# Register loads one FFN unit ahead, a sum moved to VectorE, and setup work spread over the units

### Which function is being tuned?

```python
x = x + 0.5 * ffn(layernorm(x))
x = x + attention(layernorm(x))          # 16 heads of 16, causal
x = x + 0.5 * ffn(layernorm(x))

def ffn(x):                              # 4 experts, 2 chosen per token, all sizes 256
    scores = x @ gate_W + gate_b
    top, idx = top_k(scores, 2)
    w = softmax(top)
    def expert(e):
        h = relu(layernorm(x @ W1[e] + b1[e]) * g1[e] + be1[e])
        return layernorm(h @ W2[e] + b2[e]) * g2[e] + be2[e]
    return sum(w * expert(idx)) + x
```

### What was edited?

On TensorE and VectorE the four registers of unit `n+1` are loaded during iteration `n`, one load at a time between other instructions: on VectorE behind each of the two `hl` instructions and behind each half of `u`, on TensorE behind each quarter of the transposes. In the first iteration both engines load the registers of units 0 and 1, eight loads. The first of the two sums into `acc` goes from GpSimd to VectorE, behind yn. The low part of `wqkv` is cut into three pieces of 512 columns, so that with `wo` there are four pieces, one in each of iterations 4 to 7, still on GpSimd. The eight fills of the key buffers go from GpSimd to ScalarE, one in each of iterations 10 to 17.

```diff
         def experts(eng, k, s):
-            return [[eng.value_load(table[k][0:1, m, 2 * s + b:2 * s + b + 1], min_val=0, max_val=NEXP - 1)
-                     for m in range(2)] for b in range(2)]
+            return [[expert(eng, k, s, b, m) for m in range(2)] for b in range(2)]
+
+        def expert(eng, k, s, b, m):
+            return eng.value_load(table[k][0:1, m, 2 * s + b:2 * s + b + 1], min_val=0, max_val=NEXP - 1)
 ...
 # GpSimd
             def before_attention(s):
-                if s == 4:
-                    low_weights(wqkv, st_qkv, 3)
-                if s == 5:
-                    low_weights(wo, st_wo, 4)
-                if s == 6:
-                    eng.wait_ge(sem["pool_weights"], 4)
-                if 6 <= s < 14:
-                    m, h = (s - 6) // 4, 4 * ((s - 6) % 4)
-                    eng.memset(ks[m][:, h:h + 4, :], 1.0).then_inc(sem["keys_set"], 1)
+                if 4 <= s < 8:
+                    a = (s - 4) * 512
+                    w_, st = (wqkv, st_qkv) if s < 7 else (wo, st_wo)
+                    high, low = [v[:, :, :].rearrange("p c n -> p (c n)") for v in w_]
+                    a = a if s < 7 else 0
+                    eng.wait_ge(sem["act_setup"], 3 if s < 7 else 4)
+                    eng.tensor_tensor(low[:, a:a + 512], st[:, a:a + 512], high[:, a:a + 512].bitcast(fp32),
+                                      ALU.subtract).then_inc(sem["pool_weights"], 1)
 ...
                 if 0 <= s - 3 < NU:
                     m = n - 3
+                    v = u[m % 2].rearrange("p (b k) n -> p b k n", b=2)
                     eng.wait_ge(sem["z_scaled"], at("z_scaled", m))
-                    eng.wait_ge(sem["shifted"], at("shifted", m))
-                    v = u[m % 2].rearrange("p (b k) n -> p b k n", b=2)
-                    eng.tensor_tensor(acc[m % 2], acc[m % 2], v[:, :, 0, :], ALU.add).then_inc(sem["sum_first"], 1)
                     eng.wait_ge(sem["sum_first"], at("sum_first", m))
                     eng.tensor_tensor(acc[m % 2], acc[m % 2], v[:, :, 1, :], ALU.add).then_inc(sem["summed"], 1)
 ...
 # ScalarE
             for s in range(NU + 2):
                 ffn("A", s)
+                if 10 <= s < 18:
+                    m, h = (s - 10) // 4, 4 * ((s - 10) % 4)
+                    if s == 10:
+                        eng.wait_ge(sem["pool_weights"], 6)
+                    eng.activation(ks[m][:, h:h + 4, :].rearrange("p h (t s) -> p (h t) s", s=P),
+                                   ones[:, :].unsqueeze(1).broadcast_to([P, 4 * T, P]), ACT.Copy).then_inc(sem["keys_set"], 1)
 ...
 # VectorE
             def ffn(k, s):
                 n = FIRST[k] + s
+                ahead = 0 < s and s + 1 < NU
+                if s == 0:
+                    eng.wait_ge(sem[f"table_step_{k}"], at(f"table_step_{k}", 0))
+                    held[n] = experts(eng, k, s)
+                    held[n + 1] = experts(eng, k, s + 1)
+                if ahead:
+                    held[n + 1] = [[None, None], [None, None]]
 ...
+                    if ahead:                      # behind each of the two hl instructions
+                        held[n + 1][0][c] = expert(eng, k, s + 1, 0, c)
 ...
+                    if ahead:                      # behind each half of u
+                        held[n + 1][1][b] = expert(eng, k, s + 1, 1, b)
                 if s + 1 < NU:
                     turn_low(n + 1)
                 if s < NU:
-                    if s == 0:
-                        eng.wait_ge(sem[f"table_step_{k}"], at(f"table_step_{k}", 0))
-                    held[n] = experts(eng, k, s)
                     eng.wait_ge(sem["y_rstd"], at("y_rstd", n))
 ...
+                if 0 <= s - 3 < NU:                # behind yn
+                    m = n - 3
+                    v = u[m % 2].rearrange("p (b k) n -> p b k n", b=2)
+                    eng.wait_ge(sem["shifted"], at("shifted", m))
+                    eng.wait_ge(sem["z_scaled"], at("z_scaled", m))
+                    eng.tensor_tensor(acc[m % 2], acc[m % 2], v[:, :, 0, :], ALU.add).then_inc(sem["sum_first"], 1)
 ...
 # TensorE
                     if s == 0:
                         eng.wait_ge(sem[f"table_step_{k}"], at(f"table_step_{k}", 0))
-                    held[n] = experts(eng, k, s)
+                        held[n] = experts(eng, k, s)
+                        held[n + 1] = experts(eng, k, s + 1)
+                    elif s + 1 < NU:
+                        held[n + 1] = [[None, None], [None, None]]
                     eng.wait_ge(sem["b_low"], at("b_low", n))
 ...
                                 mm = eng.matmul(v, bias[:, 2, c * P:(c + 1) * P], rows(held[m][b][j]), start=False,
                                                 stop=True)
+                            if 0 < s and s + 1 < NU:
+                                held[n + 1][c][b] = expert(eng, k, s + 1, c, b)
```

More of the change, by code:

```diff
@@ L1179, in ffn @@
                     eng.wait_ge(sem["z_ready"], at("z_ready", m - 1))
-                    for c in range(C):
+                for c in range(C):
+                    if 0 <= s - 2 < NU:
+                        m = n - 2
                         eng.wait_ge(sem["h_high"], at("h_high", m, c + 1))
@@ L1188, in ffn @@
                     eng.wait_ge(sem["summed"], at("summed", m - 2))
-                    for b in range(2):
+                for b in range(2):
+                    if 0 <= s - 3 < NU:
+                        m = n - 3
                         for j in range(2):
```

### What did one profiled run look like?

The page is one execution under the profiler, slowest core; times in us unless marked ns, Lnnn a source line. Parts: engine busy times, 40 slices in busy tenths (PEclk is TensorE's granted clock), DMA queues, the critical chain, the costliest instruction groups (busy, mean ns, idle before and its releaser), DMA issues.

```text
span 2041.4 us, 46047 instructions
## 1 busy us (share of the span) xinstructions
PE 1672.9 (82%) x14312; PEld 1278.0 (63%) x14312; DVE 1287.4 (63%) x3477; ACT 1117.3 (55%) x2787; POOL 949.6 (47%) x1288
## 2 busy tenths in 40 slices
PE   3353688899845999999999999999999829999994
PEld 3353577888842556655665665666555528888884
DVE  5655367777724666666666666666666335777774
ACT  2332355666623766666666666666665505666663
POOL 4766288878742212133222233222331144787776
PEclk9999999999967999999999999999999959999997
DMA  5231111111119664675555764646651121121110
GB/s 184 88 106 67 49 49 53 56 56 53 50 43 146 105 107 85 100 125 91 102 94 102 118 107 96 108 91 104 115 93 36 64 69 33 54 61 58 56 59 21
DMA packets 146502, 166.24 MB, mean 81 GB/s; under 512 B 16311, under 2 KB 136669, under 8 KB 146271
## 3 DMA queue, kind: packets, MB, share of 16 engines
q1 hardware_dynamic: 132046, 126.75, 33.5%
q0 software_dynamic: 13440, 35.72, 5.2%
q10 hardware_dynamic: 784, 0.81, 0.1%
HBM read 100.75 MB, written 63.25 MB: 80 GB/s over the span
## 4 chain that ended last, share of the span: by engine, by line
PE 62%; DVE 9%; issue 8%; POOL 8%; ACT 7%; DMA 2%; DVEq 2%; SPq 1%; POOLq 0%; ACTq 0%
PE bank L1347 20%; PE bank L1508 8%; PE bank L1491 7%; PE bank L1471 5%; PE bank L1536 5%; ACT space L884 4%; PE bank L1339 3%; PE bank L1354 3%; PE bank L1493 2%; DVE bm L1246 2%; PE bank L1432 2%; PE bank L1473 2%; PE bank L1420 1%; DVEq L402 1%; PE bank L1447 1%
## 5 line engine op out<-in xcount | busy, mean ns | idle before, releaser
L1246 DVE TENSOR_REDUCE bm<-bank 128x4 f32<-128x512 f32 x640 | 435.7, 687 | 281.9 <-PE bank L1473 277.6
L884 ACT ACTIVATE space<-bank 128x512 f32<-128x512 f32 x640 | 371.6, 595 | 334.6 <-PE bank L1508 202.8
L733 POOL TENSOR_TENSOR chunks<-chunks 128x512 f32<-128x512 f32 x64 | 74.1, 1158 | 558.4 <-ACT chunks L909 558.4
L832 ACT ACTIVATE space<-bank 128x256 bf16<-128x256 f32 x560 | 207.2, 375 | 203.7 <-PE bank L1420 180.6
L1471 PE MATMUL bank<-ks,qsa 96*128 96x512 bf16 (+3 forms) x1024 | 274.8, 308 | 43.9 <-DVE bm L1246 27.6
L1491 PE MATMUL bank<-qsa,ks 99*128 99x512 bf16 (+3 forms) x1024 | 268.5, 301 | 50.4 <-ACT space L884 49.4
L1347 PE MATMUL bank<-w_h,xtO_l 128*128 x1120 | 250.6, 307 | 48.2 <-issue 24.9
L1347 PEld LDWEIGHTS bank<-w_h,xtO_l 128*128 128x128 f32 x1120 | 198.0, 195 | 62.5 <-issue 62.5
L1471 PEld LDWEIGHTS bank<-ks,qsa 96*128 96x128 bf16 x1024 | 100.6, 98 | 186.8 <-DVE bm L1246 120.4
L1206 DVE SCALAR_TENSOR_TENSOR space<-bank,rs,qsa 128x256 f32<-128x256 f32 x280 | 116.4, 477 | 157.1 <-issue 103.1
L1473 PE MATMUL bank<-mask_q,identb 128*128 128x128 bf16 x1024 | 194.5, 222 | 0.0
(11 more groups left out here) (255 smaller groups left out, 4536.2 us busy)
## 6 DMA issues: line engine op xcount, KB each, us to landing
scratch<-chunks SPq DMA_DIRECT2D x64, 384.0 KB, 2.6
qsa<-scratch SPq DMA_DIRECT2D x192, 128.0 KB, 4.7
ks<-scratch SPq DMA_DIRECT2D x192, 128.0 KB, 8.1
qsa<-sorted SPq DMA_DIRECT2D x140, 132.0 KB, 2.1
x<-out_dram SPq DMA_DIRECT2D x16, 512.0 KB, 4.5
res<-out_dram SPq DMA_DIRECT2D x16, 512.0 KB, 10.5
x<-in_L_attn_x_dram SPq DMA_DIRECT2D x6, 512.0 KB, 4.1
res<-in_L_attn_x_dram SPq DMA_DIRECT2D x5, 512.0 KB, 3.7
```

Source lines behind the costliest of these rows:

```text
L832: ins = eng.activation(junk[:, (4 if done == "z" else 0) + 2 * b + m, :], halves(src(b))[:, m, :], ACT.Square, accum_out=dst[:, 2 * b + m: ...
L884: eng.activation(dst, v, ACT.Exp, scale=SCALE).then_inc(sem["exp_ready"], 1)
L1246: eng.tensor_reduce(dst, src, AX.X, ALU.max).then_inc(sem["block_maxima"], 1)
```

### What were the times without the change?

| engine | busy us | share of the span |
|---|---|---|
| PE (TensorE matmul) | 1672.9 | 82% |
| DVE (VectorE) | 1287.4 | 63% |
| ACT (ScalarE) | 1117.3 | 55% |
| POOL (GpSimd) | 949.6 | 47% |

### What was predicted before the run?

TensorE was taken to pace the FFN units at 9.33 us, GpSimd those with key fills at 10.55 us. Gains of 15 us (loads) and 16 us (setup), less 4 us at the starts, made 27 us: 2020 us, range 2003 to 2040.

### What happened to the run time?

New time over old: 1.0150, so slower.

The changed kernel takes 2078.49 us (2074.06 to 2079.14) against 2047.39 us: 1.5% slower, ratio 1.0150 with a 95% interval of 1.0121 to 1.0178. Its profiled execution took 2078.49 us, with a span of 2076.7 us, 35.3 us more than before.

A forecast was written before the change was run, and what follows sets the result against it.

The forecast's parts named there:

- the sum fits into the time that VectorE's own register loads leave free: On VectorE: the sum moved from GpSimd fits in time its own loads leave free; no separate size given.
- GpSimd gets later only by its wait for that sum: On GpSimd: the moved sum delays it only by the wait for that sum; no size given.
- TensorE's loads between the transposes: In some 57 FFN units: loads spread behind the transposes' quarters gain 0.27 us each, 15 us in all.
- the lead that TensorE's queue has over its matmuls: On TensorE: the queue's lead of some 2 us comes on top of 1.4 us of transposes, hiding most of 2.5 us loads.
- the 0.47 us hole: In each FFN unit on TensorE: the hole is the register loads; 0.2 us of it stays, gaining 0.27 us.
- eight loads at the start: Before each FFN's first unit: eight loads instead of four, some 2.5 us on TensorE, partly hidden; 4 us for both.
- The other side: At the transposes: no queue lead, 0.63 us more in 57 units, setup gain 8 us, near 2079 us; slower had 0.09.
- The setup work: Eight key-fill units give 9.8 us, two low-weight units some 3 us; with ten units' load gain, 16 us.
- the loads' share of 3 us: Within the setup's 16 us: ten units also gain the 0.27 us of the loads.

### Why was the prediction wrong?

Forecast were 2020 us and a gain; measured were 2078.49 us, 1.5% slower than before (ratio 1.0121 to 1.0178).

- **The main cause is where the moved sum stands on VectorE: it closed a round trip of 9.94 us between VectorE and GpSimd, longer than TensorE's unit of 9.33 us.** The forecast said that the sum fits into the time that VectorE's own register loads leave free, and that GpSimd gets later only by its wait for that sum. The first half held: VectorE was busy for 67% of the span. The second half is the step that failed, because that wait was put at nothing, without a reason. Behind yn, the sum cannot begin until GpSimd has sent yn's factors and VectorE has finished yn, 1.66 us; GpSimd stands still for 2.56 us in every unit before its second sum. Its own round without waits can be read before the change, in the unit behind the last key fill (L698 makes yn's factors, once in each unit):

```profile
367.84 1.04 POOL L698 TENSOR_TENSOR rs<-va,neghalf 128x4 f32<-128x4 f32 x1
...
376.55 1.04 POOL L698 TENSOR_TENSOR rs<-va,neghalf 128x4 f32<-128x4 f32 x1
```

  8.71 us, of which the sum is 1.26. 8.71 - 1.26 + 2.56 = 10.0 us, more than TensorE's 9.33 us; the trace of the changed kernel shows 9.94. Removing 1.26 us of work from GpSimd made its round 1.2 us longer. That it is the place and not the work is shown by one move: with the sum ahead of yn, still on VectorE, and all else as in the change, the kernel took 2038.85 us, 0.4% under the kernel before (ratio 0.9945 to 0.9973), and GpSimd no longer waited in front of its second sum.
- **TensorE's loads between the transposes were forecast as a gain of 15 us and are a loss.** The forecast took the lead that TensorE's queue has over its matmuls in front of the first products, some 2 us, as given at the transposes too, and left 0.2 us of the 0.47 us hole. This is the second step that failed, and it left out a wait as well. Ahead of the transposes the queue stands until VectorE's first `hl` instruction (the low part of h, read from the bank that the transposes overwrite) has ended. In FFN B from 1750 to 2000 us that wait ended 1.2 us ahead of the transposes before the change and 0.9 us in the changed kernel (medians), and four loads of 2.5 us in all meet 1.4 us of short transposes. The traces of the four kernels that load between the transposes show what the lead is worth. In the 55 units with less than 1 us of it the stretch from the first transpose to the next products took 2.87 us on average, against 1.35 us before the change, where the hole of 0.47 us stood elsewhere in the unit. In the 32 units with 1.5 us or more it took 1.69 us, 0.34 us longer, near the 0.2 us that the forecast left open. In the kernel before, these loads alone cost 28.1 us (2072.94 against 2044.84). With the first sum put back on GpSimd they cost 21.6 us (2055.61 against 2034.01), and with it on VectorE ahead of yn 12.0 us (2038.85 against 2026.84). Some 5 us of each are the eight loads at the start, below. The short lead is rarer in the same order: 12 of 26 units, 11 of 27 and 8 of 27. That the lead makes the difference is read from the traces; no run changed `hl` alone.
- **In the change as it was made, the loads cost next to nothing more.** With TensorE's loads alone put back, the kernel still took 2075.92 us (ratio 1.0153, against 1.0150 with them): the round trip of 9.94 us held TensorE back anyway, which then waited 1.0 us per unit for yn. The two losses overlap and do not add. Without the other one, the loads cost 21.6 us and the sum 41.9 us (2075.92 against 2034.01); with both, the kernel is 1.5% slower, as with the sum alone.
- **The other side was named with 2079 us, for the wrong cause.** It was to come from the loads finding no lead in the queue, 0.63 us more in each unit. That the time came out so is luck: the loads did cost TensorE time, but without them the kernel was as slow. That rival had no term for GpSimd at all.
- **The setup work was forecast to give 16 us, the loads' share of 3 us among them.** With the loads and the sum put back, so that only VectorE's loads ahead and the spread setup stay, the kernel took 2034.01 us against 2044.84 us, 10.8 us less, nearly all in FFN A. Without the loads' share the forecast was 13 us, so direction and size were about right. The two things that stay were not tried apart. In the change as it was made, the four pieces of the low weights prolonged the round trip itself, to 11.25 us, but FFN A, 12.3 us longer than B before (326.7 against 314.4), was only 2.9 us longer than B (337.0 against 334.1): the setup's gain was there, under the larger loss.
- **Eight loads at the start, forecast as 4 us for both FFNs, cost about 5 us.** Ahead of the first products the hole in the chain went from 0.40 to 2.96 us in FFN B and from 0.49 to 3.05 in A, 5.1 us in all.

### What carries over to other kernels?

When an operation moves between two engines that also exchange results in the same iteration, add up the whole round through both of them, with the wait at its new place, and not the busy time of each: here VectorE had room for the sum, but standing behind an operation that itself needs GpSimd it closed a loop of 9.94 us, and ahead of that operation the change was a gain (2038.85 us against 2047.46). Register loads go where the work ahead of them in the engine's queue outlasts them, and the queue's lead is to be read at the place itself, from the last wait ahead of it: behind short transposes, with a lead of some 1 us, loads of 2.5 us did not hide, though they were spread. When a chain lies on one engine throughout, look for a second engine whose own loop has the same period before blaming the first: here the chain showed only TensorE, and undoing TensorE's part alone gained nothing (2075.92 us, ratio 1.0153).

### What did the runs show of the hardware?

- A register load from a table in SBUF takes 0.30 us plus 0.15 us of arithmetic and 0.02 us for its bound on TensorE's queue. With the pauses between them, four that follow one another take 2.5 us, 0.63 us each (1853.0 to 1855.5 before the change). They are not counted as engine work, so the chain shows them only as "issue" ahead of the next matmuls.
- A late semaphore can show in the same guise. With the round trip in place TensorE's holes at the loads were 7.7 us in 100 us, and 3.7 us without it, with the loads in the same places. The queue stands at a wait ahead of the transposes for VectorE's first `hl` instruction: `hl` ended at 1883.16, the wait at 1883.20, and the first load followed at 1883.5. The chain names neither the wait nor VectorE there.
- Four `scalar_tensor_tensor` of 128x256 on two SBUF inputs took 2.93 us while GpSimd's sum of 1.40 us ran beside them, and 1.89 us when it did not. The Trainium skill, on its page "SBUF — State Buffer", section "SBUF: two separate sides", says that VectorE and GpSimd share a pair of ports which one of them holds for a whole instruction while the other is blocked, also for a VectorE operation with two SBUF inputs against a GpSimd operation that reads SBUF. The 1.04 us lost here agree with that. In the kernel before, the same four took 1.90 us, with GpSimd at its small statistics then. The round trip does not pass through these instructions, but `hl` stands behind them, so the loss makes `hl` later. GpSimd's sum does lie in the round trip, and took 1.40 us in place of 1.28.
